# One more kept block in a graph-layer kernel: 20 of 24 tile slots held at a row's end, four circulating, x loaded in one contiguous piece

## The chip, the cores and the metric

The kernel runs on one core of a Trainium2 chip. The time is the device time of one execution in microseconds (us); the profile's span is the part of it between the first and the last instruction of the program.

## The reference, cut to what matters

```python
# x: 8192 x 64, adj: 8192 x 8192 (dense storage), W: 64 x 64, fp32
h = maximum(layernorm(x), 0)
A = adj + I;  d = rsqrt(A.sum(axis=1))
X = h @ W + b
z = (d[:, None] * A * d[None, :]) @ X
z = (z - z.mean(0)) * rsqrt(z.var(0) + 1e-5) * gamma + beta
out = x + leaky_relu(z, 0.01)
```

The product with column c of `adj` needs the scale d of the rows c, so it needs the sums of whole rows of `adj` first. The matrix has 268 MB and doesn't fit on the chip.

## The kernel before

`adj` is cut into 16 x 16 blocks of 512 x 512 numbers (1 MB each); `adjt` holds them transposed. Block row g is a row, its blocks are (g, c). SBUF has 24 slots of one block each (`tiles`). The loads are listed by `make_steps`, row after row. A block whose product must wait for a later row's degree is either kept in its slot until then, or read twice: once row by row from `adj` as a "far" piece that only ScalarE sums (line 588), and again at the end from `adjt`. `kept_blocks` decides how many blocks right of the diagonal each row keeps (`BAND`), so that at most `HELD` slots are taken at a row's end. With `HELD = 19` five slots are left that circulate; 58 blocks are read twice.

Per row, the steps are: far pieces and blocks left of the diagonal, the diagonal block, then the kept blocks. VectorE adds each block to `racc` in two halves (line 631, two instructions a block; the first block of a row waits for the second), folds it (lines 636, 637) and closes the row with four adds of the last block (line 644). TensorE then forms the degree in `dps` (line 496, `degree`), VectorE adds the far sums (653), GpSimd makes `dinv` by a power (439) and scales `y` (443). From then on the products of column g can run (line 486, 16 instructions in a trace for each product). A slot is free when its block is both added and multiplied.

All loads go through one queue, SyncE's, in the order of the steps. `make_plan` goes through the steps with a table of costs and fixes two orders: which slot each load takes, and in which order TensorE does its products and degrees. Before a load, SyncE waits for the sum and the product of the slot's last block, and everything behind it in the queue waits too.

The prologue makes y = relu(layernorm(x)) W + b in eight chunks of eight 128-row groups. A chunk is a chain over all engines: VectorE mean (664) and difference (666), ScalarE square (573), VectorE variance (673), GpSimd power (435, `rstd`), VectorE relu and scale (678, 679), TensorE transposes (519), ScalarE copy (579), TensorE product (528), VectorE bias (684). Its stages are put between the steps: chunk t begins at step 4t (function `prologue`). x lies in two slots of `tiles` and a scratch takes a third; these three are free for blocks when all chunks are done.

At the end the eight chunks of z are normalised by ScalarE (605), added to x by VectorE (721) and stored by SyncE (424), after one `bn_aggr` over the statistics of all rows (709).

Of the kernel before, what the change touches and what calls it, by code (L numbers as in the profile page):

```python
# [5 lines left out]
P = 128  # L6
N = 8192
# [6 lines left out]
HELD = 19  # L14
# [4 lines left out]
CH = G // 2  # L19
CB = N // P // CH  # L20
# [106 lines left out]
LOAD, TURN, ADD, FOLD, PIECE, PRODUCT, DEGREE, SCALE = 2.49, 2.0, 2.4, 2.0, 2.2, 1.97, 1.3, 3.0  # L127


def make_plan(steps):  # L130
# [4 lines left out]
    for s in (*X_SLOTS, SCRATCH_SLOT):  # L135
        free_at[s] = 100.0
# [11 lines left out]
    def pe_step(until):  # L148

        ready = [u for u in waiting if u["ready"](now["pe"]) is not None]  # L150
        best = None
        for u in waiting:
            r = u["ready"](until)
            if r is not None and (best is None or (r, u["seq"]) < best[:2]):
                best = (r, u["seq"], u)
        if best is None or max(best[0], now["pe"]) > until:
            return False
        start = max(best[0], now["pe"])
        degs = [u for u in waiting if u["kind"] == "deg" and u["ready"](start) is not None and u["ready"](start) <= start]
        u = degs[0] if degs else best[2]  # L160
        waiting.remove(u)
        pe_order.append(u)
        if u["kind"] == "deg":
            now["pe"] = start + DEGREE
            y_at[u["g"]] = now["pe"] + SCALE
        else:
            begun.add(row_of(u))
            now["pe"] = start + PRODUCT
            u["m"] = len(products)
            products.append(u)  # L170
            ld = u["load"]
            free_at[ld["slot"]] = max(now["pe"], ld["sum_end"])
        return True

    def enqueue_product(ld, again):
# [3 lines left out]
        def ready(_):  # L179
# [8 lines left out]
    for step in steps:  # L188
# [26 lines left out]
        elif step["kind"] == "tile":  # L215
            if step["block"] > 1:
                now["dve"] = max(now["dve"], ld["land"]) + ADD
# [6 lines left out]
            if step["closes_row"]:  # L224
                at = now["dve"]
                u = dict(kind="deg", g=step["g"], seq=-1, ready=lambda _, at=at: at)
# [65 lines left out]
def layer_kernel(nc, x, xt, adj, adjt, w, b, gamma, beta, consts, out):  # L292
# [5 lines left out]
    loads = [s["load"] for s in steps]  # L298
    row_sum = {s["g"]: s["load"]["summed"] for s in steps if s["closes_row"]}
# [4 lines left out]
    x_t = x.rearrange("(n p i) f -> p n (i f)", p=P, i=RB)  # L304
    NB = N // P

    with ExitStack() as ctx:
# [10 lines left out]
        cst = sb("cst", [P, 2 * P + F])  # L318
        ident, swap, ones = cst[:, 0:P], cst[:, P:2 * P], cst[:, 2 * P:2 * P + F]
        w2 = sb("w2", [P, 2 * F])  # L320
        bias = sb("bias", [P, F])
        gam, bet = sb("gam", [P, 1]), sb("bet", [P, 1])
# [6 lines left out]
        stats = sb("stats", [P, 2, G, 6])  # L329
# [21 lines left out]

        def z_row(g):
# [4 lines left out]
        x_in, small_in, const_in, w_in = sem("x_in"), sem("small_in"), sem("const_in"), sem("w_in")  # L357
        w_zero = sem("w_zero")
# [40 lines left out]
        def _(sp):  # L399
            sp.dma_start(xn.rearrange("p (n k) -> p n k", n=G), x_t).then_inc(x_in, 16)  # L400
# [21 lines left out]
            for t in range(CH):  # L422
                sp.wait_ge(out_ready, t + 1)
                sp.dma_start(out[t], z_chunk(t)).then_inc(out_st, 16)
            sp.wait_ge(out_st, 16 * CH)

# [30 lines left out]
        def _(pe):  # L457
# [50 lines left out]
            def other_half(f):  # L508
# [3 lines left out]
                nc.tensor.matmul(swp, swap, stats[:, 0, f], start=True, stop=True).then_inc(swapped, 1)  # L512
# [10 lines left out]
            def h_product(t):  # L523
                if t == 0:
                    pe.wait_ge(w_in, 32)
                pe.wait_ge(ht_ready, t + 1)
                for r in range(RB):
                    mm = nc.tensor.matmul(m0[:, P * r:P * (r + 1)], h_t[:, P * r:P * (r + 1)], w2[:],  # L528
# [5 lines left out]
            for kind, u in pe_program:  # L534
                if kind in ("product", "deg"):
                    n = u["load"]["n"] if kind == "product" else row_end[u["g"]]
                    while made < 2 * CH and 4 * (made // 2) + 3 + made % 2 <= n:
# [20 lines left out]
        def _(act):  # L558
            act.dma_start(cst[:], consts).then_inc(const_in, 16)
            act.wait_ge(w_zero, 1)  # L560
            act.dma_start(w2[0:F, 0:F], w).then_inc(w_in, 16)
            act.dma_start(w2[F:P, F:P], w).then_inc(w_in, 16)
            act.dma_start(bias[:], b.unsqueeze(0).to_broadcast([P, F])).then_inc(small_in, 16)
            for s, v in ((gam, gamma), (bet, beta)):
                for half_at in (0, F):
                    act.dma_start(s[half_at:half_at + F, :], v.unsqueeze(1)).then_inc(small_in, 16)

# [36 lines left out]
            for t in range(CH):  # L604
                nc.scalar.activation(z_chunk(t), z_chunk(t), ACT.Prelu, bias=fin[:, 1:2], scale=fin[:, 0:1],
# [3 lines left out]
        def _(dve):  # L609
            nc.vector.memset(w2[:], 0.0).then_inc(w_zero, 1)  # L610
# [6 lines left out]

            sums = 0
            for step in steps:
# [36 lines left out]
                if t is not None:  # L656
                    xs = xn[:, CB * F * t:CB * F * (t + 1)].rearrange("p (b f) -> p b f", f=F)
                    if t == 0:
                        dve.wait_ge(x_in, 16)
                        dve.wait_ge(const_in, 16)  # L660
                        dve.wait_ge(small_in, 80)
# [20 lines left out]
                if t is not None:  # L682
# [3 lines left out]
                                            bias[:].unsqueeze(1).unsqueeze(1).to_broadcast([P, 2, RB, F]),  # L686
                                            ALU.add).then_inc(x_ready, 1)

            def close(ch):
# [5 lines left out]
                nc.vector.bn_stats(stats[:, 0, f, :], row).then_inc(z_stat, 1)  # L695

            dve.wait_ge(summed, sums)
            for kind, u in pe_program:
                if kind == "swap":
                    dve.wait_ge(swapped, u + 1)  # L700
                    nc.vector.tensor_copy(stats[:, 1, u, :], swp).then_inc(other_stat, 1)  # L701
# [7 lines left out]
            link(nc.vector.bn_aggr(mv[:], stats[:].rearrange("p h g s -> p (h g s)")))  # L709
# [35 lines left out]
```

## Time and profile before

| what | value |
|---|---|
| median of 3 runs | 830.08 us (828.98 to 831.28) |
| profiled execution | 828.0 us, its span 825.8 us |
| bytes moved | 336.49 MB, mean 407 GB/s over the span |
| TensorE matmul busy | 564.2 us (68%) |
| VectorE busy | 523.1 us (63%) |
| ScalarE, GpSimd busy | 143.9 us, 62.1 us |
| loads of 1 MB blocks, median time from issue to landing | 17.9 us |

The busy times are sums over stages with different limits. The time from issue to landing includes the time that a load spends behind others in the queue.

### The profile page before, as it was taken

The numbers are of one execution on the slowest core, as the hardware profiler recorded it, in microseconds if no ns is written. First come the engines' busy times: TensorE is split into PE (matmuls) and PEld (weight loads), VectorE is DVE, ScalarE is ACT, GpSimd is POOL, SyncE is SP. The second block draws the span as 40 slices with busy tenths as digits, with TensorE's granted clock in tenths as the row PEclk, the third lists the DMA queues.
The fourth block names the chain that finished last, engine by engine and source line by source line (L and its number), as shares of the span: only waits on it lengthen the run. The fifth ranks groups of instructions, "written<-read, shape, count | busy, mean of one in ns | idle before, by whom it ended". The sixth has DMA issues, their size and how long they took to land.

```text
span 825.8 us, 11139 instructions
## 1 busy us (share of the span) xinstructions
PE 564.2 (68%) x4548; PEld 408.5 (49%) x4548; DVE 523.1 (63%) x576; ACT 143.9 (17%) x191; POOL 62.1 (8%) x62
## 2 busy tenths in 40 slices
PE   0414451627382949495858687979997999888983
PEld 0313341414262727383737474848685866545541
DVE  1593866262656879796989899989999920001103
ACT  2815562434332020202010000000000000000002
POOL 0111100000000000000010101010101030111200
PEclk9998566858595969696969797969998999999997
DMA  8999989999999999999999999999999999999994
GB/s 321 420 421 419 420 363 411 423 419 419 419 420 420 421 417 419 418 419 418 418 389 416 397 418 415 420 421 420 419 419 420 418 421 419 421 421 421 420 421 156
DMA packets 53713, 336.49 MB, mean 407 GB/s; under 512 B 6176, under 2 KB 8352, under 8 KB 18080
## 3 DMA queue, kind: packets, MB, share of 16 engines
q1 hardware_dynamic: 52896, 335.57, 98.6%
q8 instruction: 36, 0.59, 0.3%
q10 hardware_dynamic: 768, 0.23, 0.1%
q14 instruction: 13, 0.11, 0.0%
HBM read 333.68 MB, written 2.10 MB: 407 GB/s over the span
## 4 chain that ended last, share of the span: by engine, by line
DMA 32%; issue 28%; PE 22%; DVE 11%; ACT 3%; POOL 3%; ACTq 1%; POOLq 0%; DVEq 0%; SPq 0%
DMA tiles<-adjt_dram 31%; PE acc L486 19%; DVE racc L631 6%; ACT tiles L588 1%; DVE racc L644 1%; POOL rstd L435 1%; PE dps L496 1%; DMA bet<-beta_dram 1%; POOL dinv L439 1%; DVE racc L636 1%; DVE tiles L721 1%; PE dps L504 1%; DVE var L673 1%; PE acc L519 1%; ACT tiles L579 1%
## 5 line engine op out<-in xcount | busy, mean ns | idle before, releaser
L486 PE MATMUL acc<-tiles,y 128*64 128x256 f32 x4096 | 498.1, 402 | 66.3 <-DMA tiles<-adjt_dram 52.7
L486 PEld LDWEIGHTS acc<-tiles,y 128*64 128x64 f32 x4096 | 347.2, 145 | 196.2 <-DMA tiles<-adjt_dram 70.4
L631 DVE TENSOR_TENSOR racc<-tiles,racc 128x1024 f32<-128x1024 f32 x300 | 353.5, 1226 | 39.7 <-DMA tiles<-adjt_dram 29.2
L588 ACT ACTIVATE tiles<-tiles 128x2048 f32<-128x2048 f32 (+3 forms) x72 | 113.2, 1574 | 230.1 <-DMA tiles<-adj_dram 230.0
L496 PE MATMUL dps<-cst,racc 128*128 128x1 f32 x128 | 26.8, 330 | 122.0 <-DVE racc L644 122.0
L496 PEld LDWEIGHTS dps<-cst,racc 128*128 128x128 f32 x128 | 25.4, 295 | 130.3 <-DVE racc L644 128.0
L693 DVE TENSOR_TENSOR tiles<-acc,racc 128x256 f32<-128x256 f32 x16 | 6.7, 416 | 112.0 <-PE acc L486 112.0
L631 DVE TENSOR_TENSOR racc<-tiles 128x1024 f32<-128x1024 f32 x32 | 38.4, 1235 | 56.9 <-DMA tiles<-adjt_dram 53.4
L439 POOL TENSOR_TENSOR dinv<-deg,power 128x4 f32<-128x4 f32 x16 | 20.6, 1286 | 544.3 <-DVE deg L653 356.7
L644 DVE TENSOR_TENSOR racc<-racc,tiles 128x512 f32<-128x512 f32 x64 | 44.3, 692 | 3.2
L594 ACT ACTIVATE deg<-dps,cst 128x4 f32<-128x4 f32 x5 | 1.3, 264 | 242.8 <-PE dps L496 242.8
L519 PE MATMUL acc<-cst,tiles 128*128 128x128 f32 x32 | 8.9, 433 | 48.7 <-DVE tiles L679 48.7
L519 PEld LDWEIGHTS acc<-cst,tiles 128*128 128x128 f32 x32 | 5.7, 216 | 51.0 <-DVE tiles L679 28.6
L602 ACT ACTIVATE racc<-dps 128x256 f32<-128x256 f32 x16 | 6.2, 385 | 138.7 <-PE dps L504 133.7
L449 POOL TENSOR_TENSOR racc<-cst,dinv 128x512 f32<-128x512 f32 x16 | 16.6, 1041 | 87.5 <-PE dps L504 87.5
L664 DVE TENSOR_REDUCE mean<-tiles 128x8 f32<-128x512 f32 x8 | 5.5, 684 | 24.6 <-DMA bet<-beta_dram 13.0
L528 PE MATMUL acc<-w,tiles 128*128 128x128 f32 x64 | 14.7, 402 | 8.8 <-ACT tiles L579 8.8
L636 DVE TENSOR_TENSOR racc<-racc 128x1024 f32<-128x1024 f32 x16 | 19.6, 1225 | 0.5
L435 POOL TENSOR_TENSOR rstd<-var,power 128x8 f32<-128x8 f32 x8 | 13.1, 1640 | 77.0 <-DVE var L674 77.0
L528 PEld LDWEIGHTS acc<-w,tiles 128*128 128x128 f32 x64 | 12.6, 293 | 12.1 <-ACT tiles L579 10.0
L701 DVE COPY stats<-dps 128x6 f32<-128x6 f32 x16 | 2.6, 162 | 21.6 <-PE dps L512 21.6
L653 DVE SCALAR_TENSOR_TENSOR deg<-dps,farsum 128x4 f32<-128x4 f32 x11 | 1.8, 162 | 21.4 <-PE dps L496 21.4
(38 smaller groups left out, 149.1 us busy)
## 6 DMA issues: line engine op xcount, KB each, us to landing
tiles<-adjt_dram SPq DMA_DIRECT2D x240, 1024.0 KB, 17.9
tiles<-adj_dram SPq DMA_DIRECT2D x43, 1024.0 KB, 18.6
tiles<-adjt_dram SPq DMA_DIRECT2D x32, 512.0 KB, 14.9
tiles<-adj_dram SPq DMA_DIRECT2D x20, 768.0 KB, 16.6
tiles<-x_dram SPq DMA_DIRECT2D x1, 2048.0 KB, 10.7
tiles<-xt_dram SPq DMA_DIRECT2D x2, 1024.0 KB, 26.4
out_dram<-tiles SPq DMA_DIRECT2D x8, 256.0 KB, 2.1
cst<-consts_dram ACTq DMA_DIRECT2D x1, 160.0 KB, 4.5
```

The costliest lines, as they stand in the source:

```text
L435: nc.gpsimd.tensor_tensor(rstd[:], var[:], power[:], ALU.pow).then_inc(rstd_ready, 1)
L439: nc.gpsimd.tensor_tensor(dinv[:, g], deg[:, g], power[:, 0:RB], ALU.pow).then_inc(dinv_ready, 1)
L449: nc.gpsimd.tensor_tensor(spread[f % 2].rearrange("p (k i) -> p k i", i=P), ident.unsqueeze(1).to_broadcast([P, RB, P]), dinv[:, ch["g"]]. ...
L486: mm = nc.tensor.matmul(row[F * h:F * (h + 1), :], y[:, RB * u["c"] + k, :], tile(ld)[:, k, HALF * h:HALF * (h + 1)], start=opens and k == ...
L496: mm = nc.tensor.matmul(dps[:, k:k + 1], rs[:, P * k:P * (k + 1)], ones[:, 0:1], start=True, stop=True)
L504: mm = nc.tensor.matmul(dps[F * h:F * (h + 1), 0:HALF], ones, spread[f % 2][:, HALF * h:HALF * (h + 1)], start=True, stop=True)
L519: mm = nc.tensor.transpose(m0[:, P * r:P * (r + 1)], xc[:, 2 * r:2 * r + 2, :].rearrange("p b f -> p (b f)"), ident)
L528: mm = nc.tensor.matmul(m0[:, P * r:P * (r + 1)], h_t[:, P * r:P * (r + 1)], w2[:], start=True, stop=True)
L588: last = nc.scalar.activation(piece(ld)[:, r], piece(ld)[:, r], ACT.Copy, accum_out=farpart[:, g % 2, k + r, at:at + 1])
L631: nc.vector.tensor_tensor(part, tile(ld)[:, 2 * a:2 * a + 2], other[:, 2 * a:2 * a + 2], ALU.add).then_inc(summed, 1)
L636: link(nc.vector.tensor_tensor(racc[:, 0:2], racc[:, 0:2], racc[:, 2:4], ALU.add))
L644: nc.vector.tensor_tensor(rs, rs, tile(ld)[:, k], ALU.add).then_inc(summed, 1)
```

## The change

`HELD` becomes 20: four slots circulate, the rows keep 64 blocks instead of 62, and 56 are read twice instead of 58. Rows 0 and 9 keep one block more. x is laid out on the host so that a partition's 16 KB are contiguous, and all small operands come in one load with the constants. A prologue chunk begins every three steps. In `row_order` block 0 is put next to block 1, after the far pieces that stood between them. The planner's costs are others, it takes a degree ahead of a product that would delay it, and it counts a row's first slot as free only after its sum. At the end, the statistics of 15 rows are aggregated ahead of the last one, and the eight chunks are closed in six steps (two of them of two chunks).

```diff
-HELD = 19
+HELD = 20
...
+PACE = 3
+TAIL = [(0, 1), (1, 1), (2, 2), (4, 2), (6, 1), (7, 1)]
...
 def row_order(g):
+    if g >= 2:
+        order.remove(0)
+        order.insert(order.index(1), 0)
...
-LOAD, TURN, ADD, FOLD, PIECE, PRODUCT, DEGREE, SCALE = 2.49, 2.0, 2.4, 2.0, 2.2, 1.97, 1.3, 3.0
+LOAD, TURN, ADD, CLOSE, FOLD, PIECE = 2.49, 2.6, 2.42, 2.95, 2.0, 2.1
+PRODUCT, COLD, DEGREE, SCALE = 1.97, 3.5, 1.6, 2.6
...
     for s in (*X_SLOTS, SCRATCH_SLOT):
-        free_at[s] = 100.0
+        free_at[s] = 80.0
...
-        start = max(best[0], now["pe"])
-        degs = [u for u in waiting if u["kind"] == "deg" and u["ready"](start) is not None and u["ready"](start) <= start]
-        u = degs[0] if degs else best[2]
+        start, u = max(best[0], now["pe"]), best[2]
+        for d in waiting:
+            if d["kind"] == "deg" and d["ready"]() < start + PRODUCT:
+                start, u = max(start, d["ready"]()), d
...
                 if step["block"] == 2:
-                    step["with"]["sum_end"] = now["dve"]
-            ld["sum_end"] = now["dve"]
+                    first = step["with"]
+                    first["sum_end"] = now["dve"]
+                    if "multiplied" in first:
+                        free_at[first["slot"]] = max(first["multiplied"], now["dve"])
+            ld["sum_end"] = now["dve"] if step["block"] > 1 else float("inf")
...
         def prologue(n, stage):
             n -= stage
-            return n // 4 if 0 <= n < 4 * CH and n % 4 == 0 else None
+            return n // PACE if 0 <= n < PACE * CH and n % PACE == 0 else None
...
-            sp.dma_start(xn.rearrange("p (n k) -> p n k", n=G), x_t).then_inc(x_in, 16)
+            sp.dma_start(xn, xn_dram).then_inc(x_in, 16)
...
             act.dma_start(cst[:], consts).then_inc(const_in, 16)
-            act.wait_ge(w_zero, 1)
-            act.dma_start(w2[0:F, 0:F], w).then_inc(w_in, 16)
...
-                    act.dma_start(s[half_at:half_at + F, :], v.unsqueeze(1)).then_inc(small_in, 16)
...
                     nc.vector.tensor_copy(stat(u, 1), swp).then_inc(other_stat, 1)
+                    if u == G - 2:
+                        dve.wait_ge(other_stat, G - 1)
+                        link(nc.vector.bn_aggr(first_stat[:, 1:3], stats[:, 0:12 * (G - 1)]))
...
-            link(nc.vector.bn_aggr(mv[:], stats[:].rearrange("p h g s -> p (h g s)")))
+            link(nc.vector.bn_aggr(mv[:], last_stat))
...
-            for t in range(CH):
-                nc.scalar.activation(z_chunk(t), z_chunk(t), ACT.Prelu, bias=fin[:, 1:2], scale=fin[:, 0:1],
+            for t, n in TAIL:
+                nc.scalar.activation(z_chunks(t, n), z_chunks(t, n), ACT.Prelu, bias=fin[:, 1:2], scale=fin[:, 0:1],
                                      alpha=SLOPE).then_inc(affine, 1)
```

What the planner makes of it stands in the order of the built programs. TensorE, around the degree of row 11 (line 496), before; `slot_in` names the slot whose block a product reads, and the product ahead of the degree is (12, 0), in slot 11:

```order
307 L486 MATMUL acc<-tiles,y 64x256 [waits x_ready,y_ready,slot_in11]
309 L496 MATMUL dps<-cst,racc 128x1 [waits deg_ready,summed]
311 L486 MATMUL acc<-tiles,y 64x256 [waits y_ready,slot_in16]
313 L486 MATMUL acc<-tiles,y 64x256 [waits y_ready,slot_in8]
...
329 L486 MATMUL acc<-tiles,y 64x256 [waits y_ready,slot_in14]
331 L486 MATMUL acc<-tiles,y 64x256 [waits y_ready,slot_in5]
333 L486 MATMUL acc<-tiles,y 64x256 [waits y_ready,slot_in11]
```

The same place of the changed program (the degree is line 519 there, products are line 509):

```order
309 L509 MATMUL acc<-tiles,y 64x256 [waits x_ready,y_ready,slot_in11]
311 L519 MATMUL dps<-cst,racc 128x1 [waits deg_ready,summed]
313 L509 MATMUL acc<-tiles,y 64x256 [waits y_ready,slot_in22]
315 L509 MATMUL acc<-tiles,y 64x256 [waits y_ready,slot_in5]
317 L509 MATMUL acc<-tiles,y 64x256 [waits y_ready,slot_in6]
...
333 L509 MATMUL acc<-tiles,y 64x256 [waits y_ready,slot_in11]
```

Row 12's first block stood in slot 11 in both. Before, slots 11, 16, 8, 14 and 5 follow each other and slot 11 is filled again with the sixth block of the row; after the change slots 11, 22, 5 and 6 do, and it is filled with the fifth. The product (12, 0) is ahead of the degree of row 11 in both.

GpSimd, at the first two degrees, before:

```order
8 L435 TENSOR_TENSOR rstd<-var,power 128x8 x5
9 L439 TENSOR_TENSOR dinv<-deg,power 128x4
10 L443 TENSOR_TENSOR y<-y,dinv 128x256
11 L435 TENSOR_TENSOR rstd<-var,power 128x8 x3
12 L439 TENSOR_TENSOR dinv<-deg,power 128x4
```

and after:

```order
8 L458 TENSOR_TENSOR rstd<-var,power 128x8 x6
9 L462 TENSOR_TENSOR dinv<-deg,power 128x4
10 L466 TENSOR_TENSOR y<-y,dinv 128x256
11 L458 TENSOR_TENSOR rstd<-var,power 128x8 x2
12 L462 TENSOR_TENSOR dinv<-deg,power 128x4
```

One more chunk's power stands ahead of the first row's `dinv`.

## Rows read from the trace of the kernel before

**Rows 1.** The page's slices: GB/s moved in 40 equal slices of the span.

```profile
GB/s 321 420 421 419 420 363 411 423 419 419 419 420 420 421 417 419 418 419 418 418 389 416 397 418 415 420 421 420 419 419 420 418 421 419 421 421 421 420 421 156
```

**Rows 2.** A window of 10 us: engines' busy time, granted clock, DMA share, GB/s.

```profile
460.00:470.00 10.00, 9.44 (x68) 5.95 (x70) 7.33 (x10) 0.00 (x0) 2.62 (x2) 0.78 0.96 383
```

**Rows 3.** DMA issues of the page: size, us from issue to landing.

```profile
tiles<-x_dram SPq DMA_DIRECT2D x1, 2048.0 KB, 10.7
```

**Rows 4.** DMA issues, single loads, issued at 119.09, 467.84, 428.90 and 507.61.

```profile
tiles<-adjt_dram SPq DMA_DIRECT2D x1, 1024.0 KB, 4.8
tiles<-adjt_dram SPq DMA_DIRECT2D x1, 1024.0 KB, 5.7
tiles<-adjt_dram SPq DMA_DIRECT2D x1, 1024.0 KB, 6.3
tiles<-adjt_dram SPq DMA_DIRECT2D x1, 1024.0 KB, 6.6
```

**Rows 5.** Single loads, issued at 106.83, 302.79 (and 342.80), 389.32, 422.21 (and 268.22), 451.82, 491.94.

```profile
tiles<-adjt_dram SPq DMA_DIRECT2D x1, 1024.0 KB, 13.1
tiles<-adjt_dram SPq DMA_DIRECT2D x1, 1024.0 KB, 10.2
tiles<-adjt_dram SPq DMA_DIRECT2D x1, 1024.0 KB, 10.0
tiles<-adjt_dram SPq DMA_DIRECT2D x1, 1024.0 KB, 9.8
tiles<-adjt_dram SPq DMA_DIRECT2D x1, 1024.0 KB, 18.6
tiles<-adjt_dram SPq DMA_DIRECT2D x1, 1024.0 KB, 19.4
```

**Rows 6.** SyncE's timeline: first issue's start, time to the last one's end, count.

```profile
106.83 12.59 SPq L421 DMA_DIRECT2D tiles<-adjt_dram  x2
302.79 6.47 SPq L421 DMA_DIRECT2D tiles<-adjt_dram  x3
342.80 6.95 SPq L421 DMA_DIRECT2D tiles<-adjt_dram  x3
422.21 7.02 SPq L421 DMA_DIRECT2D tiles<-adjt_dram  x2
451.82 16.34 SPq L421 DMA_DIRECT2D tiles<-adjt_dram  x2
491.94 16.00 SPq L421 DMA_DIRECT2D tiles<-adjt_dram  x2
467.84 0.33 SPq L421 DMA_DIRECT2D tiles<-adjt_dram  x1
```

**Rows 7.** Timeline at the ends of rows 9 and 10.

```profile
424.66 2.78 DVE L631 TENSOR_TENSOR racc<-tiles 128x1024 f32<-128x1024 f32 x2 [0.85 <-DMA tiles<-adjt_dram]
460.56 3.68 PE L486 MATMUL acc<-tiles,y 128*64 128x256 f32 x16 [8.82 <-DMA tiles<-adjt_dram]
464.17 1.13 PE L496 MATMUL dps<-cst,racc 128*128 128x1 f32 x8
```

**Rows 8.** The chain that ended last: start, us, what.

```profile
5.31 8.54 DMA bet<-beta_dram
21.68 1.10 PE acc L519 x4
26.77 1.65 POOL rstd L435
64.37 1.13 POOL dinv L439
```

**Rows 9.** Timeline of the closing.

```profile
814.37 1.02 DVE L709 BATCH_NORM_AGGREGATE mv<-stats 128x2 f32<-128x192 f32 x1
816.82 5.75 ACT L605 ACTIVATE tiles<-tiles,fin 128x512 f32<-128x512 f32 x8 [5.67 <-DVE fin L714]
817.76 5.53 DVE L721 TENSOR_TENSOR tiles<-tiles 128x512 f32<-128x512 f32 x8 [0.98 <-ACT tiles L605]
```

More of the change, by code:

```diff
@@ L148, in pe_step @@
     def pe_step(until):
-        ready = [u for u in waiting if u["ready"](now["pe"]) is not None]
         best = None
         for u in waiting:
-            r = u["ready"](until)
+            r = u["ready"]()
             if r is not None and (best is None or (r, u["seq"]) < best[:2]):
@@ L165, in pe_step @@
             y_at[u["g"]] = now["pe"] + SCALE
+            if far_pieces(u["g"]):
+                now["dve"] = max(now["dve"], now["pe"] + 0.3)
         else:
             begun.add(row_of(u))
-            now["pe"] = start + PRODUCT
+            now["pe"] = start + (COLD if start > now["pe"] + 4.0 else PRODUCT)
             u["m"] = len(products)
@@ L171, in pe_step @@
             ld = u["load"]
+            ld["multiplied"] = now["pe"]
             free_at[ld["slot"]] = max(now["pe"], ld["sum_end"])
@@ L216, in make_plan @@
             if step["block"] > 1:
-                now["dve"] = max(now["dve"], ld["land"]) + ADD
+                while step["g"] >= 1 and step["g"] - 1 not in y_at:
+                    assert pe_step(float("inf"))
+                now["dve"] = max(now["dve"], ld["land"]) + (CLOSE if step["closes_row"] else ADD)
                 if step["block"] == 2:
-                    step["with"]["sum_end"] = now["dve"]
-            ld["sum_end"] = now["dve"]
+                    first = step["with"]
[3 more added lines that the diff above has]
+            ld["sum_end"] = now["dve"] if step["block"] > 1 else float("inf")
             enqueue_product(ld, False)
@@ L225, in make_plan @@
                 at = now["dve"]
-                u = dict(kind="deg", g=step["g"], seq=-1, ready=lambda _, at=at: at)
+                u = dict(kind="deg", g=step["g"], seq=-1, ready=lambda at=at: at)
                 waiting.append(u)
@@ L298, in layer_kernel @@
     loads = [s["load"] for s in steps]
+    xt_loads = [ld for ld in loads if ld["kind"] == "xt"]
     row_sum = {s["g"]: s["load"]["summed"] for s in steps if s["closes_row"]}
@@ L328, in layer_kernel @@
         mean, var, rstd = sb("mean", [P, CB]), sb("var", [P, CB]), sb("rstd", [P, CB])
[L329 removed]
+        stats = sb("stats", [P, 12 * G + 3])
+        first_stat, last_stat = stats[:, 12 * (G - 1):12 * (G - 1) + 3], stats[:, 12 * (G - 1):]
         mv = sb("mv", [P, 2])
@@ L350, in z_chunk, with z_chunks, x_chunks, stat @@
             return pool_t[:, z_slots[t // RB][0], t % RB]
+        def z_chunks(t, n):
+            return pool_t[:, z_slots[t // RB][0], t % RB:t % RB + n]
+        def x_chunks(t, n):
+            return tile(xt_loads[t // RB])[:, t % RB:t % RB + n]
+        def stat(f, h):
+            at = 12 * f + 6 * h + (3 if f == G - 1 else 0)
+            return stats[:, at:at + 6]
         def z_row(g):
@@ L511, in other_half @@
                     pe.wait_ge(other_stat, f)
-                nc.tensor.matmul(swp, swap, stats[:, 0, f], start=True, stop=True).then_inc(swapped, 1)
+                nc.tensor.matmul(swp, swap, stat(f, 0), start=True, stop=True).then_inc(swapped, 1)
             def h_transposed(t):
@@ L536, in _ @@
                     n = u["load"]["n"] if kind == "product" else row_end[u["g"]]
-                    while made < 2 * CH and 4 * (made // 2) + 3 + made % 2 <= n:
+                    while made < 2 * CH and PACE * (made // 2) + 3 + made % 2 <= n:
                         if made % 2:
@@ L694, in close @@
                 dve.wait_ge(z_scaled, f + 1)
-                nc.vector.bn_stats(stats[:, 0, f, :], row).then_inc(z_stat, 1)
+                nc.vector.bn_stats(stat(f, 0), row).then_inc(z_stat, 1)
             dve.wait_ge(summed, sums)
```

69 lines of the change are left out of this document (31 added, 38 removed).

## The prediction

> **What bounds the kernel now.** I read the page's slices first. The DMA engines move about 420 GB/s in nearly every slice [rows 1], and no other engine is busy throughout: the kernel is a stream of loads. At that rate (421 GB/s in a quiet slice) a block of 1.049 MB takes 2.49 us. So the end is set by three things: how many bytes the stream has, how often it runs dry, and what comes ahead of it and behind it. The dry places are the first slice, the sixth and seventh (363 and 411), the twenty-first and the twenty-third [rows 1]; a window there shows 383 GB/s [rows 2].
>
> Why it runs dry at a row's end shows in the queue's timeline and in single loads. In steady flow a load is issued long before its turn: the one of 451.82 lands 18.6 us later, at 470.4 [rows 5, 6]. The next one is issued only at 467.84 [rows 6]: its slot held (11, 0), whose sum waits for the degree of row 10, which waited on TensorE behind a product of 3.68 us that had begun at 460.56 and let the degree begin at 464.17 [rows 7]. It lands 5.7 us later, at 473.5 [rows 4]. With 2.49 behind its predecessor it would have landed at 472.9, so 0.6 us were lost. A load into a queue that had been empty for longer took 4.8 [rows 4]. Between 4.8 and 5.7 lies what a load needs that has nothing ahead of it; I use the middle, 5.25.
>
> **The blocks read twice.** Two fewer: 2 x 2.49 = 5.0 us off the stream. The two are kept instead, and their add is hidden as the other adds are, beside the loads.
>
> **The load of x.** It takes 10.7 us for 2 MB [rows 3]. Two blocks of 1 MB into an empty queue would take 4.8 + 2.49 = 7.3 [rows 4], and now a partition's 16 KB lie together as a block's 8 KB do, where they were pieces of 1 KB. 3.4 us come off the head of the stream, and 321 GB/s in the first slice [rows 1] is what speaks for it. If the slow start is one of the queue and not of the pieces, nothing comes off. I take 3.4, bounds 0 and 3.4.
>
> The Trainium skill ("DMA: Bandwidth & Descriptors", Specifications) sets the least transfer for full rate at 512 B or more, and pieces of 1 KB are above that. By that rule x's layout would change nothing; this trace's 10.7 us against 7.3 stand against it.
>
> **The row ends.** Four slots circulate, so the load that waits for a slot of the new row comes one place, 2.49 us, earlier in the stream, while the release of that slot does not move: it hangs on the landing of the row's last block, its sums, the degree and a product, which stand in the same order in the changed program (the order of TensorE around row 11's degree). So I take, for each row, the landing of the load that stands in that place now, and compare it with release + 5.25:
>
> - end of row 6: the place lands at 302.79 + 10.2 = 313.0; the slot that the planner takes is that of (0, 6), released at 308.93 (the third issue of its row, [rows 6], whose end is 309.26, less 0.33 for an issue as at 467.84). 308.93 + 5.25 = 314.2: 1.2 us lost.
> - row 7: 342.80 + 10.2 = 353.0 against 349.42 + 5.25 = 354.7: 1.7.
> - row 9: 422.21 + 9.8 = 432.0; (10, 0) is free when its sum ends, 424.66 + 2.78 = 427.4 [rows 7]; 432.7: 0.7. Before, the slot of (10, 1) was waited for there, until 428.90.
> - row 10: 451.82 + 18.6 = 470.4 against 467.84 + 5.25 = 473.1: 2.7.
> - row 11: 491.94 + 19.4 = 511.3 against 507.61 + 5.25 = 512.9: 1.5.
>
> Together 7.8 (5.5 with 4.8, 10.0 with 5.7). Before, these ends lost 0.7 (the load of 428.90 landed at 435.2 [rows 4], 3.2 behind the one at 432.0), 0.6 and 0.4 (507.61 + 6.6 = 514.2 [rows 4], 2.9 behind the one at 511.3), so 1.7. The change costs 6.1 here, bounds 3.8 and 8.3. The ends of rows 5 and 8 have something left: their loads, issued at 268.22 and 389.32, landed 9.8 and 10.0 later [rows 5], and one place less leaves 7.3 and 7.5 where 5.25 is needed. Rows 3 and 4 begin with more far pieces, whose slots ScalarE frees by itself, and after row 12 six and more slots are free. A dry queue isn't made good later, since VectorE and TensorE hang behind the loads.
>
> **The start.** The slot of (0, 1) is waited for until 119.09 and its load lands at 123.9, when the one ahead had landed at 106.83 + 13.1 = 119.9 [rows 4 to 6]: 1.5 lost. In the new stream this load stands behind two blocks more (row 0's far pieces are whole blocks) and x is 3.4 shorter, so its turn is 122.4 + 5.0 - 3.4 = 124.0, if it is released by 118.75. VectorE's first step waited for the last small load, until 5.31 + 8.54 = 13.85 [rows 8]; with x landed at 0.7 + 7.3 it can begin 5.7 earlier. Against that, one more chunk's power now stands ahead of row 0's `dinv` on GpSimd (the order), and everything that needs y waits behind it: from the end of a chunk's transposes (22.8) to the end of the next power (28.4) are 5.6 us [rows 8], which `dinv`, at 64.37, did not wait for. The two cancel: release about 119.0, landing 124.25, 0.25 lost instead of 1.5. That is -1.2, with bounds -1.5 (no loss) and +2.8 (a release at 123.0, if a chunk's stages on VectorE, ScalarE and TensorE get behind row 0's adds and the first products).
>
> **The closing.** The last `bn_aggr`, 1.02 for 192 numbers [rows 9], shrinks to 15 numbers; the other 180 are done while VectorE has nothing else. I take 0.8 off, bounds 0 and 1.0. Two pairs of chunks in one step save VectorE little (eight adds take 5.53, 0.69 each), and the first pair's add has to wait for a ScalarE step that is longer than 0.72 by some 0.5: +0.3. Together -0.5, bounds -1.0 and +0.3.
>
> **The sum.** -5.0 - 3.4 + 6.1 - 1.2 - 0.5 = -4.0. The profiled execution took 828.0, so 824.0 is expected of it; the median of the runs is 2.1 above, which gives 826.1.
>
> **The rivals.**
> *The ends pay more (slower).* The first load after a dry spell isn't the only late one: at 428.90 a load took 6.3, not 4.8 [rows 4], and the window around such a place shows 383 GB/s over 10 us [rows 2]. If each of the five ends pays 1.5 more than I count, that is 7.5: 833.6. It decides from 1.3 an end. Against it: the load at 467.84 took 5.7 with its queue just as short.
> *The ends pay less.* With 4.8 for each (3.8 instead of 6.1) and no loss at the start, the sum is -6.6: 823.5. For it: the deeper a queue has run dry, the nearer to 4.8 a load was.
> *The start is late.* With a release at 122.0 the load lands at 127.25, 3.25 behind its turn: 829.1. For it: eight chunks in three steps each leave 7.5 us of stream for a chain that took 21.68 to 26.77 and on [rows 8], so VectorE may wait in every step.
> *x's load is no shorter:* its 10.7 us [rows 3] come of the queue's slow start and not of the pieces, -4.0 + 3.4 = -0.6: 829.5. Against it: the loads behind it, of 6 KB a partition, were at full rate in the second slice [rows 1]. The Trainium skill's 512 B (same page and section) would have it so.
>
> **Chances.** Forecast 0.48, ends pay less 0.17, start late 0.17, x no shorter 0.08, ends pay more 0.10. A measurement of this kernel tells about 0.3%, 2.5 us, from no change. The forecast's own spread (-1.5 to -6) puts three quarters of it beyond that: faster 0.36 + 0.17 = 0.53; the same 0.12 + 0.17 + 0.08 = 0.37; slower 0.10. The range goes from 823.0, below the case where the ends pay less, to 831.0, above the two cases near 829.
>
> **What would show it.** x's load should land about 7.3 us after its issue, and VectorE begin near 8.5. The page should count 334.4 MB. Loads issued at the ends of rows 6, 7, 9, 10 and 11 should take 4.8 to 5.7 to land, with gaps of 0.7 to 2.7 in the stream there, most at row 10, and none at rows 3 to 5 and 8. The last `bn_aggr` should be below 0.3. I would be wrong if rows 3 to 5 ran dry, if TensorE's product ahead of a degree came earlier or later than it does now, or if the slot of (0, 1) came free well after 119.

## The result and the profile after

The median of the runs went from 829.59 us (828.11 to 831.28, 22 runs) to 832.56 (828.61 to 834.87, 22 runs): a ratio of 1.003, 95% interval 1.0019 to 1.0041. The change made the kernel about 3 us slower, where 4 us faster was predicted. The profiled execution took 829.9 with a span of 827.8, 2.0 longer than that of before.

The page of the changed kernel: GB/s in 40 slices, packets, the instruction queue, and the issue of x (KB, us to landing).

```profile
GB/s 371 422 421 421 420 361 407 422 420 420 403 423 421 418 382 422 387 422 413 418 380 416 351 421 366 421 416 423 417 421 418 419 421 421 420 422 422 420 420 154
DMA packets 50290, 334.44 MB, mean 404 GB/s; under 512 B 5440, under 2 KB 5440, under 8 KB 13504
...
q8 instruction: 37, 0.61, 0.3%
...
tiles<-xn_dram SPq DMA_DIRECT2D x1, 2048.0 KB, 8.6
```

Against [rows 1] the first slice is better (371 for 321) and the bytes are fewer, but five slices between the fifteenth and the twenty-fifth stand at 351 to 387, where before the lowest was 389. The stream runs dry at five row ends, as predicted. What each costs shows in single loads. These are the changed kernel's, issued at 307.29, 307.71, 470.39 and 513.12:

```profile
tiles<-adjt_dram SPq DMA_DIRECT2D x1, 1024.0 KB, 4.8
tiles<-adjt_dram SPq DMA_DIRECT2D x1, 1024.0 KB, 8.4
tiles<-adjt_dram SPq DMA_DIRECT2D x1, 1024.0 KB, 8.2
tiles<-adjt_dram SPq DMA_DIRECT2D x1, 1024.0 KB, 8.0
```

The first of a dry queue lands after 4.8 (so also those of 121.59, 348.85, 469.97 and 512.50), as in [rows 4]. At the ends of rows 6, 10 and 11 the one behind it was issued 0.4 to 0.6 later and landed 3.75 to 4.05 behind it, not 2.49. A window in the stretch of such a second load, 475.6 to 476.8 (queue: packets, MB, share of 16 engines), shows what else the engines carried:

```profile
q1 hardware_dynamic: 72, 0.48, 98.4%
q8 instruction: 1, 0.02, 4.8%
```

The second line is an instruction fetch, one 16 KB packet of instructions: 4.8% of 16 engines over 1.2 us are 0.92 us of a single engine. Other fetches in the stream took 0.9 to 1.1.

Where the time went, from issue and landing of every load (lost: what a landing lies beyond 2.485 behind the one ahead, in proportion for pieces under 1 MB):

| place | predicted loss | first load: issue, to landing, lost | loads behind it: lost | sum after | sum before |
|---|---|---|---|---|---|
| start of row 2 | 0.25 | 121.59, 4.8, 1.7 | 1.4 | 3.1 | 2.6 |
| end of row 6 | 1.2 | 307.29, 4.8, 0.8 | 1.6 | 2.4 | 0 |
| end of row 7 | 1.7 | 348.85, 4.8, 0.3 | 0.4, 0.9 | 1.6 | 0.5 |
| end of row 9 | 0.7 | 428.41, 6.0, 1.4 | 1.1 | 2.5 | 1.1 |
| end of row 10 | 2.7 | 469.97, 4.8, 2.0 | 1.4 | 3.4 | 1.1 |
| end of row 11 | 1.5 | 512.50, 4.8, 1.4 | 1.3 | 2.7 | 0.4 |

The five ends lose 12.6 where they lost 3.1, the start 0.5 more than before, and the rest of the stream (23.16 lost in all, 14.02 before) 0.8 less: +9.1. Two blocks give -5.0, x lets the stream begin 2.1 earlier, and from the last landing to the end are 15.0 in both: +2.0, the difference of the spans.

### The profile page after: what moved, and what is told of

Same layout as the page of the kernel before. It is cut to its first block, busy times and chain, and to the rows that moved or that the text cites. A ratio compares the mean times of both kernels' runs of the same rounds, so it can differ in the third digit from the quotient of the medians.

```text
span 827.8 us, 11121 instructions
## 1 busy us (share of the span) xinstructions
PE 560.2 (68%) x4548; PEld 405.8 (49%) x4548; DVE 528.9 (64%) x580; ACT 139.1 (17%) x181; POOL 65.2 (8%) x62
## 2 busy tenths in 40 slices
DMA packets 50290, 334.44 MB, mean 404 GB/s; under 512 B 5440, under 2 KB 5440, under 8 KB 13504
## 4 chain that ended last, share of the span: by engine, by line
PE 32%; DMA 29%; issue 27%; DVE 7%; POOL 3%; SPq 1%; ACT 0%; ACTq 0%; DVEq 0%; POOLq 0%
PE acc L509 29%; DMA tiles<-adjt_dram 29%; DVE racc L644 3%; PE dps L519 1%; DVE racc L657 1%; POOL rstd L458 1%; POOL dinv L462 1%; DVE racc L649 1%; PE dps L527 1%; PE acc L506 1%; SPq L436 1%; POOL y L466 0%; DVE tiles L737 0%; DVE racc L650 0%; DVE var L685 0%
## 5 line engine op out<-in xcount | busy, mean ns | idle before, releaser
L644 DVE TENSOR_TENSOR racc<-tiles,racc 128x1024 f32<-128x1024 f32 x304 | 359.0, 1227 | 48.1 <-DMA tiles<-adjt_dram 37.8
L601 ACT ACTIVATE tiles<-tiles 128x2048 f32<-128x2048 f32 (+3 forms) x68 | 108.9, 1604 | 238.6 <-DMA tiles<-adj_dram 238.6
L542 PE MATMUL acc<-cst,tiles 128*128 128x128 f32 x32 | 8.2, 409 | 34.1 <-DVE tiles L691 17.3
L549 PE MATMUL acc<-cst,tiles 128*128 128x128 f32 x64 | 15.1, 410 | 22.7 <-ACT tiles L592 22.7
L549 PEld LDWEIGHTS acc<-cst,tiles 128*128 128x128 f32 x64 | 12.9, 300 | 26.1 <-ACT tiles L592 24.9
L542 PEld LDWEIGHTS acc<-cst,tiles 128*128 128x128 f32 x32 | 5.4, 207 | 35.8 <-issue 18.3
L458 POOL TENSOR_TENSOR rstd<-var,power 128x8 f32<-128x8 f32 x8 | 14.9, 1868 | 72.3 <-DVE var L686 72.3
## 6 DMA issues: line engine op xcount, KB each, us to landing
tiles<-adjt_dram SPq DMA_DIRECT2D x32, 512.0 KB, 15.1
```

The source lines that it names most:

```text
L458: nc.gpsimd.tensor_tensor(rstd[:], var[:], power[:], ALU.pow).then_inc(rstd_ready, 1)
L542: mm = nc.tensor.transpose(m0[:, P * r:P * (r + 1)], xc[:, 2 * r:2 * r + 2, :].rearrange("p b f -> p (b f)"), ident)
L601: last = nc.scalar.activation(piece(ld)[:, r], piece(ld)[:, r], ACT.Copy, accum_out=farpart[:, g % 2, k + r, at:at + 1])
L644: nc.vector.tensor_tensor(part, tile(ld)[:, 2 * a:2 * a + 2], other[:, 2 * a:2 * a + 2], ALU.add).then_inc(summed, 1)
```

## The experiments

**The kept block alone.** `HELD = 19` in the changed kernel.

```diff
-HELD = 20
+HELD = 19
```

> The changed kernel with HELD = 19: five slots circulate and 58 blocks are read twice, as before; x's contiguous load, the pace, the closing and the planner stay changed. T1 (a dry row end costs its first load and about 1.3 us more on the second load behind it, and the repeated runs of the changed kernel pay somewhat more than its profiled execution): the row ends cost 9 to 12 us more than with five slots circulating, the two blocks give 5.0 back, so this kernel is 4 to 7 us below the changed one and 1 to 3 us below the one before (the shorter load of x, 2.2), with row ends that lose less than 4 us together. T0 (the prices of the prediction, 6.1 for the ends): it is only 1.1 us below the changed one. T2 (the loss comes of the prologue's pace, the planner or the closing, not of the fourth slot): it is within 1 us of the changed kernel, or above it.

825.43 us (824.7 to 826.91), ratio to before 0.9959 (0.9944 to 0.9973): the fastest kernel here with h19t8 below, faster than both. By the two ratios it is 5.9 us below the changed kernel, by the medians 7.1: 5 to 6 more than T0 gives. Two blocks are worth 5.0, so by these times the slot that no longer circulates cost 11 to 12. The streams of single profiles say 7 to 12: 14.3 are lost here, 15.9 in a second profile (h19b below), 23.2 and 26.2 in two of the changed kernel. The start of row 2 has little part in it. Its loads lose 3.1 in the changed kernel and 2.3 here: 0.6 in one of 1 MB (the expectation for early37 below counts this one alone) and 1.7 in the two halves of 512 KB behind it, where a fetch ran at 129.69.

**The rows apart.** A limit of 20 for some rows only; each of these keeps one block more than HELD = 19.

```diff
-HELD = 20
+HELD = [19] * 9 + [20] * 7      # late9;  early37: [20] * 9 + [19] * 7;  early45: [19] * 4 + [20] * 2 + [19] * 10
-            if all(t < HELD for t in taken[g:c + 1]):
+            if kept[g] == c - g - 1 and all(taken[r] < HELD[r] for r in range(g, c + 1)):
```

> The changed kernel with 20 slots taken only at the ends of rows 9 to 15 and 19 at those before: row 9 keeps one block more than with HELD = 19, 57 blocks are read twice, row 0 and the ends of rows 3 to 7 are as with HELD = 19 (825.4 us). T1 (each dry end costs its first load and, behind it, an instruction fetch of 1.2 to 1.5 us that the level engines have to pay again): the ends of rows 9, 10 and 11 cost 5 to 6.5 us more than with HELD = 19, one block gives 2.5 back: 828 to 830 us. T0 (only the first load): they cost 2.5 to 3.5 more, 825 to 826.5.

830.84, ratio 1.003 (1.0013 to 1.0047): 0.0071, 5.9 us, above HELD = 19 with one block less to load, so three ends cost 8.4: T0 is out, and T1's 5 to 6.5 is too little. In the profiles the loads of rows 10 to 12, behind these ends, lose 10.7 where they lose 3.9 with HELD = 19.

> The changed kernel with 20 slots taken only at the ends of rows 0 to 8 and 19 at those behind: row 0 keeps one block more than with HELD = 19, 57 blocks are read twice, the ends of rows 9 to 11 are as with HELD = 19 (825.4 us). T1: the start of row 2 costs 2.4 us more (its two late loads lost 3.07 in the changed kernel, one lost 0.6 with HELD = 19) and the ends of rows 6 and 7 about 3 more, one block gives 2.5 back: 827 to 829.5 us; its price and that of the kernel with late rows alone add up to the 7.0 between the changed kernel and HELD = 19. T0 (only the first loads, and a start that loses nothing): 824 to 825.5.

827.48, ratio 0.9985 (0.9972 to 0.9997): 2.2 above HELD = 19, so start and ends 6 and 7 cost 4.7. The two differences add up to 8.1, a little over the 5.9 to 7.1 between HELD = 19 and 20, each being known to 1.5 to 2 us by the intervals. The total is T1's, its parts are not: in the profiles the start costs 0.8 more than with HELD = 19 (3.1 for 2.3), not 2.4, and the loads of rows 7 and 8 cost 2.1 more (3.8 for 1.7). The dearer half is rows 9 to 11.

**Is it an instruction fetch?** Three kernels of loads alone, the last two with TensorE running:

```python
for k in range(total):                     # SyncE; LEAD, EVERY = 32, 14
    if k >= SLOTS: landed(k - SLOTS)
    if k in dry: landed(k - 1 - dry[k])    # all but dry[k] loads have landed
    sp.dma_start(pool_t[:, k % SLOTS], adjt[g, c]).then_inc(slot_in[k % SLOTS], 16)
...
for k in range(total):                     # TensorE, in drain_pe0 and flow_pe
    pe.wait_ge(slot_in[k % SLOTS], 16 * (k // SLOTS + 1))
    for _ in range(RB): nc.tensor.matmul(ps[0:64, 0:256], zero[:, 0:64], zero[:, 0:256], start=True, stop=True)
```

> Leaves out the whole computation (its output is zeros): 256 loads of 1 MB through SyncE's queue into 24 slots, and nothing else. Every 14 loads the queue waits until all but j loads have landed, j = 0, 1, 2, 3 in turn, four times. T0 (only the first load after a dry spell is late, by 4.8 - 2.49 = 2.3 us from issue): a full drain (j = 0) costs 2.3 us plus SyncE's wake-up, the second load follows 2.49 behind the first, and j = 1 costs under 0.5. T1 (the second load is late too): after a full drain the first load lands 4.8 after its issue and the second 3.7 to 3.9 behind it, 3.6 us in all; j = 1 costs about 1, j = 2 and 3 nothing.

Loads of drain issued at 82.72, 83.09 and 83.56, behind a full drain:

```profile
tiles<-adjt_dram SPq DMA_DIRECT2D x1, 1024.0 KB, 4.8
tiles<-adjt_dram SPq DMA_DIRECT2D x1, 1024.0 KB, 6.9
tiles<-adjt_dram SPq DMA_DIRECT2D x1, 1024.0 KB, 8.9
```

They land at 87.5, 90.0 and 92.5, 2.5 apart. The four full drains cost 2.37 to 2.44 each, those that left one, two or three loads nothing (one load, six behind a wait that left two, lost 0.7 for a reason that the trace doesn't show). So T0 holds for a queue of loads alone: what T1 saw in the full kernel is not in the queue.

> Leaves out the whole computation (its output is zeros): the 256 loads of 1 MB of the run drain, with a full drain of the queue every 14 loads, and beside them TensorE, which after each landing does four small matmul calls on zeros, 32 instructions of its two kinds, so that it fetches instructions at about the pace of the changed kernel. TF (the second late load behind a dry spell is an instruction fetch: 16 KB in one packet on one DMA engine, 1.0 us, which puts that engine behind all others that the dry spell has just brought level): each drain still costs its first load 2.4 us, and one load among those behind it, the one in which the next fetch falls, lands 1.1 to 1.5 us late; a period of 14 loads takes 14 x 2.485 + 2.4 + about 1.2 = 38.4 us. TV (the second loss comes of something else in the full kernel, such as VectorE's and TensorE's reads of SBUF): no load behind the first is late by more than 0.3, and a period takes 37.2.

> Leaves out the whole computation (its output is zeros): as the run drain_pe0, TensorE's small matmuls too, but every 14 loads the queue waits only until all but three loads have landed, so that it never runs dry. TF: the fetches cost the stream less than 0.6 us each here, because they fall on different engines and an engine that is behind is not the one that the next fetch meets; a period of 14 loads takes 34.8 to 35.6 us, 2.8 to 3.6 less than with a drain. A rival (TF2): every fetch costs the stream its full 1.0 to 1.3 us, dry queue or not: a period takes 36.5 or more, and the drain by itself costs only its 2.4.

Loads of drain_pe0 issued at 197.53, 197.91 and 198.38, and the queue in the window 205.8 to 207.2:

```profile
tiles<-adjt_dram SPq DMA_DIRECT2D x1, 1024.0 KB, 4.8
tiles<-adjt_dram SPq DMA_DIRECT2D x1, 1024.0 KB, 6.9
tiles<-adjt_dram SPq DMA_DIRECT2D x1, 1024.0 KB, 9.9
...
q8 instruction: 1, 0.02, 3.9%
```

The third lands at 208.3, 3.5 behind the second, and the fetch (from 206.08 on) runs in between. All 16 drains cost 2.2 to 2.5 in the first load; behind 12 of them one load, the one in which the next fetch falls, pays 1.0 to 1.55 more. Behind the four others the next fetch came only while the queue was drained again, or later; there nothing more is lost, but for 0.6 in the same load that lost 0.7 in drain. TensorE did 16 instructions a load in these kernels, not the 32 of the expectation, and so fetched 16 times for 256 loads, where the changed kernel fetches 37 times for 332. Now 16 periods of 14 loads, from landing to landing, first of drain_pe0 (stretch and its length, busy times, granted clock, DMA share, GB/s):

```profile
83.89:694.82 610.93, 448.87 (x1792) 235.93 (x1792) 0.00 (x0) 0.00 (x0) 0.97 0.93 385
```

and of flow_pe:

```profile
84.03:642.18 558.15, 434.71 (x1792) 226.91 (x1792) 0.00 (x0) 0.00 (x0) 1.00 1.01 420
```

38.2 and 34.9 a period: a drain beside fetches costs 3.3, alone 2.4. Both kernels fetched 16 times, 14 of them in these stretches. In flow_pe one of the 14 cost 1.3 and the others nothing; the first of all, at 34.20 in a stream that had only begun, cost 1.5. TF, then. How far the DMA engines are out of step shows in the 16 marks with which each load ends, as many as there are engines. Without fetches (drain) a load's marks lie 0.3 to 1.15 apart. In flow_pe they lie 0.6 apart up to the first fetch and 2.1 to 3.9 from there on. In drain_pe0 a drain brings them to 0.2 to 0.9, and the next fetch to 1.5 to 2.2.

The Trainium skill ("Runtime: NRT & Kernel Launch", Instruction fetch mechanics) says that instructions are fetched in blocks of 16 KiB and that the cost is mostly hidden. The size agrees (0.26 MB in 16 packets); the cost is mostly hidden in flow_pe, and it isn't behind a drain.

**The changed kernel once more, and a TensorE kept busy.**

> The changed kernel itself, profiled once more, beside the others on one chip. Its runs lie in two groups, near 830 and near 833.3 us. If the profiled execution is of the upper group, its stretches show where the 3 us are: by TC, in colder row ends (the awaited slots released 1 to 2 us later at two or three of the ends of rows 6 to 11, with a granted clock of 0.850 to 0.854 over the span instead of 0.856 to 0.860); by a rival (a slower memory), in the time per block of the undisturbed stream, 2.50 instead of 2.485 us.

833.0 us, span 830.7, and further runs of 830.0 to 833.6. It loses 3.0 more in the stream than the first profile. At the end of row 10 its second load isn't late (issued at 473.43, the third at 475.24):

```profile
tiles<-adjt_dram SPq DMA_DIRECT2D x1, 1024.0 KB, 6.3
tiles<-adjt_dram SPq DMA_DIRECT2D x1, 1024.0 KB, 8.5
```

The first landed at 477.2, the second at 479.7, 2.5 behind, the third at 483.7, 4.0 behind; the fetch ran at 479.88, and no other between 476 and 479.7. In the first profile it ran at 475.76, in the second load. The late load is the one in which the fetch falls. The slots come free later too, by 1.9 at the end of row 7 and 3.0 in the issue of row 11's. Window 348 to 352 of the first profile, and of this:

```profile
348.00:352.00 4.00, 4.00 (x40) 2.60 (x38) 3.84 (x4) 0.60 (x1) 0.00 (x0) 1.00 0.81 287
```

```profile
348.00:352.00 4.00, 4.00 (x30) 2.41 (x28) 3.85 (x4) 0.00 (x0) 0.00 (x0) 0.75 0.47 186
```

TensorE had come back to its upper level (2.4 GHz) in the first and was there for part of the window only in the second (0.75), with 30 instructions done for 40. That speaks for TC at this end; an undisturbed load takes 2.485 in both, so not for a slower memory. TC isn't all of it: the loads of the rows behind the five ends lose 15.1 for 13.1 (more at rows 7, 10 and 11, less at 6 and 9), and those of rows 3 to 6 lose 1.3 more, for which TC has nothing.

```diff
+            def warm(g):
+                pe.wait_ge(summed, row_sum[g] - RB - WARM_BACK)
+                for _ in range(WARM_N):
+                    nc.tensor.matmul(dps[:, TS - P:TS], ident, ident, start=True, stop=True)
```

> The changed kernel with 40 extra small matmuls on TensorE (their result is not used) ahead of the product and the degree at the ends of rows 5 to 12, started when the row's last four adds are still to come, so that TensorE is busy before them. TC (the release of the awaited slot hangs on a TensorE at the lower clock: a product of 3.68 and a degree of 1.87 us where they take 1.73 and 1.05 at the upper one): the slot is released 1.5 to 2.7 us earlier at each of five ends, 5 to 8 us less in all, 825 to 828 us, and the runs lie in one group. TV (the release hangs on the landing of the row's last block and on VectorE, and TensorE would be early anyway): no change within 1.5 us, 831 to 834. TD (the extra matmuls themselves delay the product): slower than the changed kernel by 1 us or more.

831.02 (827.19 to 834.5), ratio 1.0028: TC's 825 to 828 is missed. In its profile, of the fastest of its 12 executions (827.19, span 825.0), rows 6 and 7 lose under 1 together, for 4.0; rows 10 and 11 lose 3.3 and 3.5, no less than without. Timeline of TensorE at the end of row 11:

```profile
495.63 9.84 PE L541 MATMUL dps<-cst 128*128 128x128 f32 x77
505.39 1.95 PE L525 MATMUL acc<-tiles,y 128*64 128x256 f32 x16
507.27 1.05 PE L535 MATMUL dps<-cst,racc 128*128 128x1 f32 x8
```

Product and degree are short now (3.68 and 1.44 in the changed kernel), but the extra matmuls ran until 505.47, and the product's block had landed at 502.4: TD there. The edit gives at the ends of rows 6, 7 and 9 and takes 0.8 at row 11's, so the size of TC stays open. Its loads agree with TF once more: those issued at 466.34 and 466.76 landed 2.55 apart, and the 1.3 was lost two loads on, where the fetch of 476.17 fell.

**x alone.** The kernel before with x laid out contiguously.

```diff
-            sp.dma_start(xn.rearrange("p (n k) -> p n k", n=G), x_t).then_inc(x_in, 16)
+            sp.dma_start(xn, x).then_inc(x_in, 16)
```

> The kernel before with one edit: x laid out on the host so that a partition's 16 KB are contiguous, loaded in one piece; small operands, pace, planner and closing as before. T0 (the price of the prediction): x lands 7.3 us after its issue instead of 10.7, and the kernel is 3.4 us faster. T1 (a load of 2 MB into a queue that has never run takes about 8.6, as in the changed kernel): x lands 8.3 to 8.7 after its issue, 2.0 to 2.4 earlier, and the kernel is up to 2.3 us faster. T2 (an earlier x only moves a loss to the start of row 2, whose awaited slot comes free no earlier): the stream is 2 us earlier up to there, the two loads behind the spell lose 2 more, and the kernel is within 1 us of before.

None of the three: 834.85, ratio 1.0077 (1.0058 to 1.0097), 6.4 us slower. x does land after 8.3, and yet VectorE's first step (timeline: start, us; in brackets the idle time ahead of it and what ended it):

```profile
19.22 0.69 DVE L663 TENSOR_REDUCE mean<-tiles 128x8 f32<-128x512 f32 x1 [18.23 <-DMA bet<-beta_dram]
```

The last small load lands at 19.1, where it landed at 13.85 [rows 8]: the constants took 8.4 instead of 4.5, and those behind them followed. The slot of (0, 1) came free at 124.31, 5.2 later than before [rows 4, 6]. The stream itself gained little, since the loads behind x came later: its first 14 MB had landed at 40.92, before at 41.55, and with HELD = 19, where the constants come in one load, at 39.37. Presumably the small loads of the other queue wait longer on the shared engines when the pieces of x ahead of them are larger. The Trainium skill ("DMA: Bandwidth & Descriptors", Queues, rings and completion order) says that an engine changes queues only at a packet's end; no run here shows it, since the trace has no packet's engine. In the changed kernel one load of 257 KB replaces the small ones, and VectorE began at 9.65: x's layout needed that one load. The one load without the layout wasn't run.

**The pace alone**, four steps a chunk in the changed kernel (`PACE = 4`).

> The changed kernel with a prologue chunk every four steps, as before, instead of every three. TA (the slot of (0, 1) comes free 2.5 us later than in the kernel before because the tighter pace puts more chunk work of VectorE, TensorE and GpSimd ahead of row 0's and row 1's degrees): it is released at 118.5 to 120 instead of 121.6, and the two loads behind it lose 1 to 2.5 us less. TB (the release hangs on when row 1's sums are done, which wait for VectorE's total work whatever the pace): it is released at 121 to 122.5, the loss is the same, or more, since x's slots and the scratch slot come free later and the loads that wait for them come late.

843.8. Neither: the last far piece of row 2 goes into a slot of x, and SyncE issued it only at 119.45, when the last chunk was done (the window around it):

```profile
104.00:124.00 20.00, 10.57 (x60) 7.73 (x60) 3.82 (x8) 14.23 (x15) 1.62 (x2) 0.67 0.24 89
```

14.4 us of stream are lost (89 GB/s). The planner counts these slots free at 80. With `PACE = 3` the last chunk was done at 98.75, later than that and still in time, since the queue was full; with 4 it was done at 119.42. What the pace does to the slot of (0, 1) couldn't be read from this run.

**The closing**: eight steps of one chunk, with HELD = 19.

> The changed kernel with HELD = 19 and the closing in eight single chunks instead of six steps. TS (two 512 KB stores issued behind each other hold up the last stores, which land 1.0 later than in the kernel before, and this eats what the shorter last statistics give): from the last block's landing to the end 14.0 us instead of 15.0, and 0.5 to 1.0 us less in the median than with HELD = 19 alone. TP (the price of the prediction: pairs cost 0.3, the shorter statistics give 0.8): 14.6 to 14.8, within 0.5 us in the median.

825.88 (823.68 to 826.95), 0.9960: the same as HELD = 19 within the spread. In the profiles 14.3 from the last landing to the end, 14.95 with six steps. The last store was issued within 5.2 of the first in both, but behind the pairs' stores the last two take 2.95 to land, and 2.0 to 2.2 without pairs. TS on the mechanism, too small for the median.

**One block more where 7 us of queue were expected.**

> The changed kernel with 20 slots taken only at the ends of rows 4 and 5, where the load that waits had 7 us of queue left in the kernel before, and 19 everywhere else: rows 4 and 9 keep one block more and row 6 one less, 57 blocks are read twice. T1 (a kept block costs nothing where the queue does not run dry): 2.5 us less than with HELD = 19 (825.4), 822.5 to 824, below both kernels. TR (four circulating slots cost at any row end, by a clock or by the slots themselves): 825 or more.

828.33 (824.93 to 830.57), ratio 0.9994: TR by the median, though its profiled execution has the shortest span of all profiles, 823.0. So again:

> The kernel early45 once more, one look. If its time is above 827: by T4 (four circulating slots pay at the ends of rows 4 and 5 too, in the executions in which the last block of the row or TensorE's clock comes late), the loads behind the ends of rows 4 and 5 lose 2 us or more beyond the first profile's 1.5; by T5 (the later ends, rows 9 to 11 with five circulating slots, are what varies) these lose 2 us or more beyond its 2.6, and rows 4 and 5 the same; by TM (a slower memory) the undisturbed loads land 2.50 apart instead of 2.485.

> The kernel early45 a third time, with the same expectations as for the second look: T4 losses at rows 4 and 5, T5 losses at rows 9 to 11, TM 2.50 us for an undisturbed load.

> The changed kernel with HELD = 19 once more, one look beside the two of early45: 824.5 to 827 us, with losses at the end of row 10 (2.8 in its first profile) as the largest, and no loss above 1.2 at rows 3 to 8. Above 827 would say that its five timed runs were lucky.

827.17, 827.35 and 827.58, with the kernel before at 829.01 beside them. There weren't 7 us of queue left: row 6 keeps one block less than with HELD = 19 and begins with far pieces of 512 and 768 KB, and in all three profiles the queue was nearly empty at the end of row 5. The piece that waited there, in the first profile (issued at 267.96, when the load ahead had 1.1 to go):

```profile
tiles<-adj_dram SPq DMA_DIRECT2D x1, 512.0 KB, 4.3
```

It lost 2.0, and the same piece 1.8 and 2.0 in the other two. All loads of row 6 lose 3.0, 4.7 and 3.6 (0.1 and 0.6 in the two profiles with HELD = 19), which is about the 2.5 that the block saves, or more. So T1's condition, a queue that doesn't run dry, wasn't met, and what a kept block costs where it is met stays untested. In the second profile the load behind that piece (issued at 269.60, landing 8.0 later) lost 2.4 where it had lost nothing, which is T4; the second and the third also lost 1.0 and 1.3 more at the start of row 2. And HELD = 19 reached 827.6, above the 827 from which its expectation calls the five timed runs lucky.

## Why the prediction was wrong

**The row ends: the step that failed.** "With 2.49 behind its predecessor it would have landed at 472.9, so 0.6 us were lost" counts a dry spell by its first load alone. The first loads lost 5.9 at the five ends, where 7.8 was taken and 5.5 would follow from 4.8 instead of 5.25. The loads behind them lost 6.6, which the sum doesn't have, and for the kernel before it leaves them out as well (3.1 at these ends, not 1.7). So the ends cost 9.5, not 6.1. Of the 6.0 between the forecast's -4.0 and the +2.0 of the spans that is 3.4; the start is 1.7, x 1.3, the closing 0.4, and the rest of the stream gave 0.8 back.

What the loads behind lose is the instruction fetch, 0.9 to 1.1 us on one DMA engine; the load that it delays loses 0.9 to 1.6, and what it loses beyond the packet's own time isn't explained. Ahead of the five ends the 16 marks of a load lie 1.6 to 2.4 apart, and a fetch on an engine that is ahead moves no landing. A dry spell brings the engines level (0.35 to 0.5 apart at four ends, 1.55 at row 9's), and the next fetch shows in full (1.7 to 2.3 apart again). That the fetches go to different engines is inferred from flow_pe; the trace doesn't number a packet's engine. The rival "the ends pay more" had the mechanism ("the first load after a dry spell isn't the only late one") and a price near it, 1.5 an end; it got 0.10. That its 833.6 lies so near the 832.56 is partly luck: with cheaper first loads the ends cost 0.7 each more than counted, and the start and x did the rest. Its evidence was in the trace of before, in the load issued at 119.47, behind the 4.8 of [rows 4]:

```profile
tiles<-adjt_dram SPq DMA_DIRECT2D x1, 1024.0 KB, 8.1
```

It landed 3.7 behind that one, and the prediction doesn't have it. "The load at 467.84 took 5.7 with its queue just as short" said nothing of the load behind.

**Places and order** were right: dry at rows 6, 7, 9, 10, 11, most at row 10, and no load of 1 MB lost above 0.3 at rows 4, 5 and 8 in the first profile. At row 3's end one load lost 1.0 with 8.9 from issue to landing, at row 4's a piece of 768 KB 0.6 with 8.8, and the second profile lost 0.7 at row 4's and 1.0 at row 5's: not dry, and not free.

**The start: wrong sign.** Loss 0.25 was predicted, 3.1 came, against 2.6 before: +0.5, not -1.2. The slot came free at 121.6, not 119.0. VectorE did begin earlier, by 4.3 (9.65 for 13.98) where 5.7 was expected, but row 1's degree began at 112.84 instead of 111.35 and its `dinv` took 1.96 instead of 1.01. "The two cancel" left out the 0.95, and 1.4 of the head start; why the degree came later all the same isn't shown. The bound (+2.8) held.

**x: over-sized.** 8.6, not 7.3; 2.1 off the head of the stream, not 3.4. The 2 MB have 257 KB of constants beside them (0.6 us at 420 GB/s); the other 0.7 stay open. And the layout alone brought the stream only 0.6 forward. By the Trainium skill's 512 B rule ("DMA: Bandwidth & Descriptors", Specifications) nothing would have come off; 10.7 with pieces of 1 KB and 8.3 to 8.6 with 16 KB stand against it here too, by less than predicted.

**The closing:** the last `bn_aggr` shrank as predicted, from 1.02 to 0.22. The paired stores took it back: 0.0, not -0.5.

**Blocks read twice:** -5.0, and 334.44 MB, as predicted.

**Profile and median.** The median of before lies 1.6 above its profile by the 22 runs (2.1 was taken); the changed kernel's runs spread further, and its median lies 2.7 above its first profile. Later slots at dry ends, with a lower granted clock (0.852 over the span for 0.860), are in the second profile and have at most 2.0 of its 3.0; where the rest comes from stays open.

## What to carry to other kernels

When a transfer stream runs dry, don't price the gap by its first load: follow the stream on until landings are evenly spaced again, for whatever else uses the DMA engines (instruction fetches here) is paid anew once they are level; here 2.4 us became 3.3 on average, and 3.7 where a fetch fell in. So a buffer that keeps the queue full can be worth more than the bytes that it would save: each of the two blocks saved 2.5 us, and holding one slot more for them cost about 11 (7 to 12 by single profiles). And an edit at the head of a stream is priced with all queues beside it: x's layout alone made the kernel 6.4 us slower, and needed the one load for all constants.

## What the runs showed of the hardware

- An instruction fetch is a 16 KB packet of 0.9 to 1.15 us on one DMA engine; the full kernels before and after made 36 and 37, with about 9,100 TensorE instructions. In a full stream 14 of them cost 1.3 us together (flow_pe); beside drains 12 of 14 cost 1.0 to 1.55 each, and the two that came while the queue was drained cost nothing (drain_pe0).
- Fetches put the DMA engines out of step: the 16 marks of a load lie 0.3 to 1.15 us apart without fetches, 2.1 to 3.9 in a full stream with them, and 0.2 to 0.9 behind a drain.
- A queue that has drained fully costs 2.4 us of stream; one with a single load of 1 MB left costs nothing.
- Contiguous pieces of 16 KB for x delayed the small loads of the other queue: 160 KB of constants took 8.4 us instead of 4.5, the last of the seven small loads behind them landed 5.2 us later.
